# Load order, first-layer landings, lag powers and instruction order in a fused four-layer residual kernel

**Profiler page.** How to read it: one execution, slowest core, us unless ns; L and a number is a source line. 1 busy time by engine, 2 the same in 40 slices (tenths; PEclk the granted TensorE clock), 3 DMA queues, 4 the chain that set the end, 5 groups by cost and what they waited for, 6 DMA issues and landing times.

```text
span 157.4 us, 2358 instructions; the slowest of 8 cores (150.6 to 157.4 us)
## 1 busy us (share of the span) xinstructions
PE 136.9 (87%) x826; PEld 109.7 (70%) x826; DVE 112.4 (71%) x218; ACT 70.8 (45%) x143; POOL 77.0 (49%) x100
## 2 busy tenths in 40 slices
PE   1089988999994599999799999999999999699990
PEld 1079463465684599898699887699998585487630
DVE  2770598599989457698856866994557878778683
ACT  3531987836691591623811243632233431173360
POOL 5770255865637100088588978095786601340030
PEclk9999999999999559999999999999999999999999
DMA  3799999998998100000000000000000000000303
GB/s 80 164 325 302 320 300 294 242 246 203 313 225 292 37 0 0 0 0 4 0 0 0 0 4 0 0 2 4 0 0 0 0 4 0 0 0 0 133 2 133
DMA packets 6381, 14.28 MB, mean 91 GB/s; under 512 B 674, under 2 KB 1186, under 8 KB 6370
## 3 DMA queue, kind: packets, MB, share of 16 engines
q1 hardware_dynamic: 4322, 7.60, 16.5%
q0 software_dynamic: 1776, 6.43, 14.0%
q10 hardware_dynamic: 272, 0.11, 0.4%
HBM read 13.09 MB, written 1.05 MB: 90 GB/s over the span
## 4 chain that ended last, share of the span: by engine, by line
PE 66%; DVE 13%; DMA 12%; ACT 2%; issue 2%; POOL 1%; SPq 1%; DVEq 0%; ACTq 0%; POOLq 0%
PE bank L1316 28%; DMA work<-in_L_cond_Wsoma 8%; PE bank L1526 6%; PE bank L1490 6%; DMA work<-in_x 4%; PE bank L1309 4%; PE bank L1461 3%; PE bank L1347 3%; PE bank L1580 2%; PE bank L1367 2%; PE bank L1504 2%; PE bank L1372 2%; DVE work L999 1%; DVE w_land L1066 1%; DVE wg_r L863 1%
## 5 line engine op out<-in xcount | busy, mean ns | idle before, releaser
L1316 PE MATMUL bank<-x2h,wg_r 128*128 128x256 f32 x192 | 25.8, 293 | 0.6 <-DVE x2h L1004 0.6
L1316 PEld LDWEIGHTS bank<-x2h,wg_r 128*128 128x128 f32 x192 | 25.1, 198 | 1.4 <-DVE x2h L1004 0.7
L429 POOL TENSOR_TENSOR work<-work 128x448 f32<-128x448 f32 (+6 forms) x28 | 21.5, 766 | 6.8 <-DVE work L1055 4.4
L1055 DVE TENSOR_TENSOR work<-bank,work 128x512 f32<-128x512 f32 (+7 forms) x32 | 13.2, 450 | 9.9 <-PE bank L1461 7.2
L1309 PE MATMUL bank<-ident,work 128*128 128x128 f32 x64 | 11.3, 305 | 6.1 <-DMA work<-in_x 5.4
L381 POOL TENSOR_TENSOR work<-work,scal 128x1 f32<-128x1 f32 x6 | 2.0, 331 | 28.6 <-DVE work L989 19.2
L1309 PEld LDWEIGHTS bank<-ident,work 128*128 128x128 f32 x64 | 8.4, 156 | 9.7 <-DMA work<-in_x 6.1
L1347 PE MATMUL bank<-w_land,work 128*128 128x512 f32 x32 | 15.1, 595 | 0.0
L1316 PE MATMUL bank<-th,wtemp_r 128*128 128x256 f32 x96 | 12.7, 288 | 1.3 <-DVE th L1078 1.3
L1066 DVE TENSOR_TENSOR w_land<-bank,blend_n 128x512 f32<-128x512 f32 x16 | 10.8, 688 | 4.3 <-PE bank L1490 4.2
L1316 PEld LDWEIGHTS bank<-th,wtemp_r 128*128 128x128 f32 x96 | 11.8, 188 | 2.6 <-issue 2.6
(11 more groups left out here) (194 smaller groups left out, 284.4 us busy)
## 6 DMA issues: line engine op xcount, KB each, us to landing
work<-in_L_cond_Wg SPq DMA_DIRECT2D x2, 1024.0 KB
work<-in_x SPq DMA_DIRECT2D x4, 256.0 KB, 4.7
w_land<-in_L_cond_Wtemp SPq DMA_DIRECT2D x1, 1024.0 KB, 8.5
work<-in_L_cond_Wsoma SPq DMA_DIRECT2D x1, 1024.0 KB, 12.6
w_land<-in_L_cond_Wout SPq DMA_DIRECT2D x1, 1024.0 KB, 11.7
out<-work SPq DMA_DIRECT2D x2, 256.0 KB, 2.1
out<-w_land SPq DMA_DIRECT2D x2, 256.0 KB, 2.2
prep<-in_L_cond_Wn SPq DMA_DIRECT2D x1, 256.0 KB, 9.2
```

The lines of the kernel that those rows point to most:

```text
L429: g_.tensor_tensor(dst, dst, src, ALU.add).then_inc(S["acc_ready"], 1)
L1055: ins = v_.tensor_tensor(dst, src, g_q[p][:, 2 * half:2 * half + 2, :, 0:width], ALU.mult)
L1316: ins = mm(dst, weight[:, w_part, first_block + a, o * P:(o + 1) * P], act[:, x_part, a], start=(not onto and a + w_part + x_part == 0), s ...
```

**Starting point.**

| | before |
|---|---|
| median of 3 runs | 156.99 us (156.31 to 166.63) |
| the profiled execution's own time | 159.36 us |
| its span (slowest core; others 150.6 to 154.0) | 157.4 us |
| TensorE (PE) busy | 136.9 us, 87% |
| VectorE (DVE) / ScalarE (ACT) / GpSimd (POOL) busy | 112.4 / 70.8 / 77.0 us |
| read from HBM | 13.09 MB |
| chain that ended last | PE 66%, DVE 13%, DMA 12% |

**Reference program.**

```python
x = x + (einsum('bnh,boh->bno', x, W[s]) + b[s])                 # L0: one of 8 matrices, by batch
h = relu(x @ W1[l] + b1[l])                                      # L1: one of 10 adapters, by batch
x = x + layernorm(x + h @ W2[l] + b2[l]) * gamma[l] + beta[l]
# L2, on x of (T=128, 512)
ctx   = causal_ema(x, tau_ctx)                                   # h_t = alpha h_{t-1} + x_t
gated = x * sigmoid(concat(x, ctx) @ Wg.T + bg)
mod   = 0.5 + sigmoid(gelu(x @ Wn1.T + bn1) @ cond_256.T + bn2)  # (T, 32)
temporal = sum_d softmax(cond_1024)[d] * causal_ema(gated * mod[..., d], tau_d)
gate  = sigmoid(temporal @ Wtemp.T + btemp)
soma  = gelu(x @ Wsoma.T + bsoma)
x = x + layernorm((soma * gate) @ Wout.T) * gamma + beta
# L3: neighbours along both axes, zX, zY, zR by batch
x = x + zX * lap_x(x) + zY * lap_y(x) + zR * x * (1 - x)
```

**Change tried.**

- SyncE's queue: x of batches 0 and 1 first; x of 2 and 3, the blend and Wn1 wait for the first gather; then the context half of Wg, Wn1, Wsoma, the x half of Wg, Wtemp, Wout. gamma and beta of L2 come by a broadcast load of their own in place of a gather and two spreads.
- Landings: one for each batch of W1 (2 before), three for W0 (2 before); the gathers wait for less.
- Lag powers: alpha^j is no longer multiplied into the blend (`vj`, 8 blocks of 128x512, made once) but into the modulation (`ms`, 8 parts for each pair), so that the two lags of a weight tile lie side by side and each tile takes 2 products where those with two lags took 4.
- The blend and Wn1 come laid out in blocks from the host: no turn of the blend on TensorE.
- Banks of their own for the turn of x2 of batch 3 and for the turns of batches 2 and 3 of the chunk states; the last copy and turn in halves.
- The splits of Wtemp go from GpSimd to VectorE; the Laplacian matrices are made early; the store of batch 2 goes to ScalarE's queue; the square-root table is no longer called for ahead of its use; the first-layer products stand behind two warm-up calls instead of three.
- The lists of all engines are reordered.

```diff
             def load_x(b):
+                if b >= 2:
+                    sp.wait_ge(S["w0_loaded_0_0"], 16)
             def load_matrix(n):
                 if n == WG_CTX:
-                    sp.wait_ge(S["w0_loaded_0_0"], 16)
-                if n == SOMA:
-                    sp.wait_ge(lo_made[WG_CTX], CC)
-                if n >= TEMP:
-                    sp.wait_ge(S["l0_done"], 2 * (n - TEMP + 3))
+                    sp.wait_ge(S["w0_loaded_1_1"], 16)
+                elif n == OUT:
+                    sp.wait_ge(lo_made[WG_X], CC)
+                else:
+                    sp.wait_ge(S["l0_done"], {WG_X: 4, SOMA: 6, TEMP: 8}[n])
...
             load_ids()
+            load_x(0)
             load_x(1)
+            load_blend()
             load_x(2)
-            load_x(0)
-            load_matrix(WG_X)
+            load_x(3)
             load_matrix(WG_CTX)
-            load_x(3)
-            load_matrix(TEMP)
             load_wn1()
             load_matrix(SOMA)
+            load_matrix(WG_X)
+            load_matrix(TEMP)
             load_matrix(OUT)
+            load_out_vectors()
...
-        W0_AT = 2 * [w0_land[:, 0], w0_land[:, 1]]
-        W1_AT = 2 * [w1_land[:, 0], w1_land[:, 1]]
+        W0_AT = [w0_land[:, 0], w0_land[:, 1], work[:, plan["acc"][0]:plan["acc"][0] + CC * C], w0_land[:, 0]]
+        W1_AT = [w1_land[:, n] for n in range(NB)]
...
-            def mod_on_lo_rows(p):
-                a_.activation(msh[:, :], m_q, ACT.Copy, scale=lo_rows[:, :]).then_inc(S["msh_ready"], 1)
+            def mod_on_lo_rows(p, w):
...
+                for k_, j in enumerate(W_TILES[w]):
+                    a_.activation(ms_part(w, k_), m_q.rearrange("p (r t) -> p r t", r=2)[:, :, 0:NK * (Q - j)], ACT.Copy,
+                                  scale=alpha_lo[:, j:j + 1]).then_inc(S["msh_ready"], 1)
...
-            def mod_split(p):
-                v_.tensor_tensor(ms[:, :, :].rearrange("p r t -> p (r t)"), m_q,
-                                 msh[:, :].bitcast(f32), ALU.subtract).then_inc(S["ms_ready"], 1)
+            def mod_split(p, w):
+                for k_, j in enumerate(W_TILES[w]):
...
+                    v_.scalar_tensor_tensor(part, m_q.rearrange("p (r t) -> p r t", r=2)[:, :, 0:NK * (Q - j)], alpha_j[:, j:j + 1],
+                                            part.bitcast(f32), ALU.mult, ALU.subtract).then_inc(S["ms_ready"], 1)
...
             def chunk_weights(p, n):
-                for j in W_TILES[w]:
-                    width = NK * (Q - j)
-                    for a in (2 * half, 2 * half + 1):
-                        ins = mm(RING[n % 2][:, at_:at_ + 2 * width], vj[:, j, a * P:(a + 1) * P], ms[:, :, 0:width],
-                                 start=True, stop=True)
+                for a in range(2):
+                    o = (2 * half + a) * P
+                    ins = mm(RING[n % 2][:, a * cols:(a + 1) * cols], blend_r[:, o:o + P], ms[:, at_:at_ + cols], start=True, stop=True)
...
             # ScalarE's list, around the last L1 batch
-            hi_part(SOMA, 0)
             x1_turned(3)
-            copy_ln(8)
-            mod_gelu(0)
-            relu(3)
-            hi_part(SOMA, 1)
+            x2_turned(1)
+            hi_part(SOMA, 0)
...
             # TensorE's list, its beginning
             x_turn(0)
-            blend_turn()
             x_turn(1)
+            warm_up(1)
             warm_up(2)
-            x_turn(2)
-            warm_up(1)
-            warm_up(0)
             l0(0, 0)
```

More of the change, by code:

```diff
@@ L31, in cond_resid_kernel @@
     NT = 2 * len(W_TILES)
+    TILE_COLS = [2 * NK * sum(Q - j for j in js) for js in W_TILES]
+    TILE_ENDS = [sum(len(js) for js in W_TILES[:w + 1]) for w in range(len(W_TILES))]
     N_ADD = 2 * (Q - 1)
@@ L134, in cond_resid_kernel, with ms_part @@
         amath = sb("amath", [P, 2, C], f32r)
-        ms = sb("ms", [P, 2, T], f32r)
-        msh = sb("msh", [P, W2], f32r)
+        ms = sb("ms", [P, sum(TILE_COLS)], f32r)
+        def ms_part(w, k_):
+            at_ = sum(TILE_COLS[:w]) + 2 * NK * sum(Q - j for j in W_TILES[w][:k_])
+            return ms[:, at_:at_ + 2 * NK * (Q - W_TILES[w][k_])].rearrange("p (r t) -> p r t", r=2)
         R0 = work[:, plan["acc"][0]:plan["acc"][0] + CC * C].rearrange("p (a c) -> p a c", a=CC)
@@ new lines, in load_matrix, with load_out_vectors, load_blend @@
+                sp.dma_start(MATRICES[n][3], MATRICES[n][0].rearrange("(a p) c -> p a c", p=P)).then_inc(raw_loaded[n], 16)
+            def load_out_vectors():
+                rows = vec_rows[vec_rows.shape[0] - VECS:vec_rows.shape[0] - VECS + 2].rearrange("(o r) c -> o (r c)", o=1)
+                sp.dma_start(gamma_beta_t[:, :], rows.to_broadcast([P, 2 * C])).then_inc(S["out_vectors_loaded"], 16)
+            def load_blend():
+                sp.wait_ge(S["w0_loaded_0_0"], 16)
+                sp.dma_start(early[:, C:C + CC * D], blend).then_inc(S["blend_loaded"], 16)
@@ L316, in gather_w0 @@
             def gather_w0(b, half):
-                if b >= 2:
-                    pool.wait_ge(S["l0_done"], 2 * (b - 2) + half + 1)
+                if b == 3:
+                    pool.wait_ge(S["l0_done"], 2)
                 else:
@@ L499, in _ @@
             add_terms(1, 9)
+            x2_plus_beta(0)
+            x2_plus_beta(1)
+            x2_plus_beta(2)
+            x2_plus_beta(3)
             rstd2(0)
+            neighbours(0)
             rstd2(1)
-            neighbours(0)
             neighbours(1)
@@ L633, in tn_copy @@
                 act.wait_ge(S["acc_ready"], N_ADD * (b // 2 + 1))
-                a_.activation(tn[:, b % 2], B_C[:, :], ACT.Copy).then_inc(S["tn_ready"], 1)
+                if b == LAST:
+                    for half in (slice(0, C // 2), slice(C // 2, C)):
+                        a_.activation(tn[:, b % 2, half], B_C[:, half], ACT.Copy).then_inc(S["tn_ready"], 1)
+                else:
+                    a_.activation(tn[:, b % 2], B_C[:, :], ACT.Copy).then_inc(S["tn_ready"], 1)
             def t_hi(b):
@@ L730, in _ @@
             logs()
+            pick_copy()
             x_turned(0)
-            pick_copy()
+            vector_hi()
+            copy_ln(0)
             x_turned(1)
-            vector_hi()
+            copy_ln(1)
+            copy_ln(2)
+            x1_turned(0)
+            relu(0)
             exps()
-            hi_part(WG_X, 0)
[L737 to L759, removed]
+            x_turned(2)
+            x1_turned(1)
+            relu(1)
@@ new lines, in _ @@
+            copy_ln(3)
+            x2_hi(0)
+            x_turned(3)
+            copy_ln(4)
+            x1_turned(2)
+            x2_turned(0)
+            blend_hi()
+            hi_part(WG_CTX, 0)
+            hi_part(WG_CTX, 1)
+            hi_part(WG_CTX, 2)
+            hi_part(WG_CTX, 3)
+            relu(2)
+            x2_hi(1)
+            copy_ln(5)
+            copy_ln(6)
+            copy_ln(7)
+            mod_weights()
+            x1_turned(3)
+            x2_turned(1)
+            hi_part(SOMA, 0)
@@ new lines, in _ @@
+            mod_tanh(0)
+            mod_scaled(0)
+            mod_on_lo_rows(0, 0)
+            mod_on_lo_rows(0, 1)
+            mod_on_lo_rows(0, 2)
+            hi_part(TEMP, 0)
+            hi_part(TEMP, 1)
+            hi_part(TEMP, 2)
+            wg_tanh(0, 0)
+            wg_tanh(0, 1)
+            mod_on_lo_rows(0, 3)
+            mod_rows(0)
+            hi_part(OUT, 0)
+            soma_gelu(0, 0)
+            amat_hi(0)
+            mod_on_lo_rows(0, 4)
+            x2_hi(2)
+            x2_hi(3)
@@ L791, in _ @@
+            soma_gelu(0, 1)
+            hi_part(TEMP, 3)
+            g_hi(0)
+            x2_turned(2)
+            x2_turned(3)
             hi_part(OUT, 1)
             hi_part(OUT, 2)
-            wg_tanh(0, 1)
-            amat_hi(0)
-            hi_part(TEMP, 3)
-            x2_hi(2)
-            x2_turned(2)
-            soma_gelu(0, 0)
-            x2_hi(3)
-            soma_gelu(0, 1)
-            g_hi(0)
-            x2_turned(3)
+            hi_part(OUT, 3)
             mod_gelu(1)
+            g_hi(1)
@@ L804, in _ @@
+            amat_hi(1)
             mod_tanh(1)
             mod_scaled(1)
+            mod_on_lo_rows(1, 0)
+            tn_copy(0)
+            wg_tanh(1, 0)
+            mod_on_lo_rows(1, 1)
             mod_rows(1)
-            g_hi(1)
-            amat_hi(1)
-            wg_tanh(1, 0)
-            tn_copy(0)
+            mod_on_lo_rows(1, 2)
+            mod_on_lo_rows(1, 3)
             t_hi(0)
-            mod_on_lo_rows(1)
-            hi_part(OUT, 3)
-            diagonals()
+            tn_copy(1)
@@ L848, in _ @@
             whole_copy()
+            store_whole()
+            root_table()
         @block.vector
@@ L1168, in _ @@
             y_stats(1)
-            lo_part(WG_CTX, 3)
+            x2_lo(0)
             y_aggregate(1)
             centred(1)
-            x2_lo(0)
-            lo_part(WG_X, 1)
             x2_row(1)
```

(151 more changed lines are left out.)

319 lines of the change are left out of this document (144 added, 175 removed).

**After the run.** Run time went down by 3.6%.

| | before | after |
|---|---|---|
| median | 157.79 us | 152.17 us |
| ratio to before, 95% interval | | 0.9639 (0.9524 to 0.9753) |
| ratio, measured again later | | 0.9564 (0.9446 to 0.9682) |
| span of the slowest core of the profiled execution | 157.4 us | 148.9 us |
| median span of the eight cores | 152.5 us | 146.7 us |

The kernel is faster by 3.6 per cent, 5.6 us, where 10 us were forecast (147 us). The slowest core of the profiled executions fell by 8.5 us, the median core by 5.8 us. The execution shown for before was a long one (159.36 us).

The account below looks back on a forecast made before the run. Loads bound the kernel ahead of the second layer's gates, TensorE behind them. Terms of 5 + 4 + 2 + 2 - 1 = 12 us, less 2 for new waits, gave 147 us, 10 below 157, range 141 to 152.5.

Parts of the forecast that it names:

- The head start of L0: First-layer products start near 10.5 us instead of 15.67, through two turns, 16 warm-up products and an earlier x: 5 us gained.
- The term for the gates: At the second layer's gates: batch 3's copy no longer waits for Wsoma, fewer slow products; 6.4 us, of which 4 counted.
- The paired products: Weight tiles: two matrix products in place of four in 12 of 20 tiles, at 0.2 us each: 2 us gained.
- The Laplacian matrices and the splits: Matrices, 2.0 us of the chain ahead of the split, go to the front; eight splits for one take back 1.
- New waits in the lists: In the engines' reordered lists: new waits, for which 2 us were taken off the summed gain of 12.
- The rival on the slow side: If Wsoma and Wg's first half load successively, 12.6 us each, gates start at 60 us or later: 161 us, chance 0.04.

**Why the prediction was right in direction and too large.**

The prediction said faster, by 10 us to 147 us in a range of 141 to 152.5; measured were 152.2 us at first, inside the range by 0.3 us only, and 5.6 us of gain (ratio 0.964, and 0.956 in a second measurement). That the range held is partly luck: the largest term of the gain hardly arrived, and the rest came from terms that were nearly all too large.

**The main cause of the gain** is that TensorE no longer stops or slows at the gates and works off the stretches behind them with less work and fewer waits. From the gates' start on, the change gains 5.4 us: 2.2 up to the first Wsoma product, 2.5 in the weight tiles up to the first state product, 0.6 at the end. Two experiments show 2.9 of the 5.4. In the kernel before, moving ScalarE's copy for batch 3 ahead of the first Wsoma split, and nothing else, shortened the first of these stretches to 16.2 us on every core (from 17.1 to 22.8, median 18.0), where the change has 15.8; and going back to one product for each lag in the changed kernel lengthened the stretches behind by 1.1 us. The other 2.5 us are read from the traces.

**The head start of L0** was the step that failed. Its start was predicted well: 10.5 us, median of eight cores, as forecast. But the prediction counted 5 us of it at the end, less whatever part of 2 us for new waits fell on it. Measured, 0.4 us arrive at the gates (median of each core's gain), as the stretch from the first L0 product to the gates grows from 28.9 to 33.6 us. TensorE had few waits in the old front, and the new one cannot keep up with the earlier start: its waits between the first product and the gates sum to 4.1 to 7.0 us on the eight cores where they were 0.5 to 1.6, most of them for VectorE, and about 1.0 us is more busy time. A start delayed on purpose by 3.9 us, with 32 more short products ahead of it, moved the gates by 3.1 us, so the front is one chain from the first product, and no landing holds the gates. A reordering of VectorE's and TensorE's lists brought 0.7 us back by the first Wsoma product; where the rest of the longer chain is won or lost stays open.

**The term for the gates**, 4 us for the wait and the slow products around Wsoma's landing, was right in mechanism and too large. It was read from the slowest core of one execution, which had a wait of 3.8 us. Another core of the same execution, core 4, had a quarter of that:

```profile
48.79 1.16 PE L1367 MATMUL bank<-work,w_land 128*128 128x128 f32 x8 [0.94 <-ACT work L547]
```

The stretch gave 2.2 us in the median, of which 1.8 are this wait and the clock, as the run with the copy alone moved shows.

**The paired products** (2 us) gave 1.1 us, measured by putting the separate products back. The working does not give its 2 us either: two products fewer in each of 12 tiles at 0.2 us each would be 4.8 us, at 0.2 us for each tile 2.4, and no row gave the 0.2. The 1.1 us is 0.09 us for each of the 12 tiles. The busy time of the weight products fell by 1.8 us in that comparison (8.6 to 6.8 us, 64 and 40 records); a shorter busy time is not all found again in the span, with VectorE's products and GpSimd's sums taking turns with TensorE on the same banks.

**The Laplacian matrices and the splits** (2 us gained, 1 us paid) gave nothing together: the stretch in which they stand takes 16.3 us before and 16.4 after. The 2.0 us of the matrices was VectorE's time on a chain of waits; TensorE itself waited only 0.49 us there before, so that place had no more than this to give. The eight splits of the second pair take 2.4 us of VectorE where one took 0.42, so they cost 2.0 us and not 1, as much as the matrices had taken: the two moves pay for one another on VectorE. That VectorE has no room left there is shown by putting the matrices and their factors back in the middle of the changed kernel, a block of 3.6 us: TensorE waited 3.72 us and the kernel took 4.5 us more, about four fifths of the gain. The Trainium skill, "VectorE: DVE Perf Modes", section "The TRN2 errata", says that operations from SBUF pay a fixed latency for each instruction, so that many small ones cost more than one large; the trace agrees: the split of 32 columns takes 0.24 us and that of 256 columns 0.48.

**New waits in the lists** were put at 2 us. In the front they are 4.5 us more than before on core 4 (3.7 in the medians of eight), and behind the first Wsoma product 1.3 us less (2.0 against 3.3 on the same core). Of the 3.1 us gained there, 1.1 are shown by an experiment and 1.3 are read from these waits. The rest, about 0.7, has no experiment; the first two weight tiles (0.6 us), which now stand ahead of the first Wsoma product and so in the stretch before, are as much as that.

**The rival on the slow side**, Wsoma and Wg landing one after the other at 60 us, did not come about. On the slowest core they were issued at 35.5 and 35.9 us and landed in 7.9 and 11.5 us, side by side, and the first gate products need the other half of Wg, which had landed at 33.9. Before, Wsoma took 12.6 us from 39.1 on, with Wtemp, Wn1 and the last gather issued shortly ahead of it (34.0, 34.4 and 38.4 us) and Wout behind it (42.7). The loads of core 3, before and then after:

```profile
work<-in_L_cond_Wsoma SPq DMA_DIRECT2D x1, 1024.0 KB, 12.6
```

```profile
work<-in_L_cond_Wsoma SPq DMA_DIRECT2D x1, 1024.0 KB, 7.9
```

The Trainium skill, "DMA: Bandwidth & Descriptors", section "Issuing engines are not separate DMA queues", says that transfers of all issuing engines share the same 16 DMA engines. By that rule a load takes as long as what runs beside it makes it, and the traces agree: 7.9 us against 12.6 for the same 1,024 KB, with less issued around it.

**What to carry to other kernels.**

An earlier start is only worth what the engines behind it can take: before counting it to the end, add up which waits of the old front were hiding behind the late start (here 1.2 us of waits became 4.9), and read VectorE's list for what stands ahead of each row that TensorE needs next. Read a wait's price on several cores, not on the slowest alone, as that one is the outlier by selection. When a change moves one block off an engine's tight stretch and adds another to it, price both in that engine's time: here 2.0 us went and 2.0 us came. And count a block on a chain of waits as a gain only up to the wait of the engine that bounds the stretch (here 0.49 us).

**What the runs showed of the hardware.**

With the Laplacian matrices and their factors put back in the middle, TensorE waited 3.72 us and lost clock behind it: 0.52 granted from 98 to 100 us, near the lower of the levels of 1.2 and 2.4 GHz (0.83 in the mean of 90 to 100 us), and 4.43 us for 24 products that take 3.07 at the full clock. The Trainium skill, "TensorE: Matmul & The Clock Gate", section "What's actually happening", has the two levels and that an idle array falls to the lower one; the trace agrees. So this wait costs about 1.4 us more than it shows.

Where an operation of VectorE with two operands in SBUF meets an elementwise operation of GpSimd in these traces, one of them waits for the other. With the matrices put back, one of the four equal operations of VectorE that finish them takes 1.36 us where the others take 0.34: it runs from 93.39 to 94.75 us, and GpSimd's operation from 93.33 to 94.59; it is so on all eight cores. In the changed kernel it hits one of the four Wg splits ahead of the gates on all eight cores (1.76 us in place of 0.68). It can fall on either side: on core 5 of the first profile after a split that starts 0.08 us behind GpSimd's operation takes 1.35 us, and on cores 2 and 7 the same split, as far behind, takes 0.31 us and GpSimd's operation 1.56 in place of 1.32. An operation of VectorE that read one of its operands from PSUM at such a place kept its 0.68 us (core 4, at 93.56 us, beside GpSimd from 93.35 to 94.81).

On cores 1 and 3 of the profiled execution after, the last L0 product of batch 0 is recorded to end at 14.2 us (core 3), and VectorE, ScalarE and GpSimd, which all wait for it, go on only at 17.2 to 17.7 us:

```profile
13.45 0.79 PE L1346 MATMUL bank<-vec_r,pick_r 128*128 128x512 f32 x1
```

```profile
17.19 0.69 DVE L989 TENSOR_TENSOR work<-bank,work 128x512 f32<-128x512 f32 x1 [5.74 <-remote]
```

On core 4 the same step follows its product at once (14.30 and 14.34 us). The two cores are the slowest of the execution, 1.6 and 2.2 us above the median core. The Trainium skill, "Perfetto Trace Analysis", section "Tensor Engine Instruction (MATMUL, LD_WEIGHTS)", says that the end of a product in the profile is computed from its size and not observed, which fits a product that really ended later; no run here shows what held it.
